# A transformer layer with eight experts: one expert's weights split inside the slot loop, unread matmuls, and a norm applied by ScalarE alone

**Trace summary.** The page is one execution under the profiler, slowest core; times in us unless marked ns, Lnnn a source line. Parts: engine busy times, 40 slices in busy tenths (PEclk is TensorE's granted clock), DMA queues, the critical chain, the costliest instruction groups (busy, mean ns, idle before and its releaser), DMA issues. The chain is left out here.

```text
span 307.5 us, 9653 instructions
## 1 busy us (share of the span) xinstructions
PE 255.5 (83%) x3844; PEld 235.2 (76%) x3844; DVE 217.5 (71%) x497; ACT 134.7 (44%) x311; POOL 103.8 (34%) x208
## 2 busy tenths in 40 slices
PE   1999959988779689959766736999999999999864
PEld 1997857976568578759755635999999999988754
DVE  0388653768447667996679992699977677767876
ACT  1233442444622246441311452885576556754400
POOL 4011000020000101000256721466888687887400
PEclk9999965999859669965796555999999999999989
DMA  7997400000500005040611676211122112210423
GB/s 256 406 396 280 182 4 4 2 4 2 182 4 2 4 2 181 3 176 11 217 36 72 200 270 221 85 43 56 44 64 64 51 44 64 65 31 28 127 93 102
DMA packets 15035, 31.37 MB, mean 102 GB/s; under 512 B 2056, under 2 KB 11856, under 8 KB 13968
## 3 DMA queue, kind: packets, MB, share of 16 engines
q1 hardware_dynamic: 12112, 23.67, 22.5%
q0 software_dynamic: 1728, 4.20, 3.9%
q10 hardware_dynamic: 1152, 2.90, 2.5%
HBM read 22.95 MB, written 7.81 MB: 100 GB/s over the span
## 5 line engine op out<-in xcount | busy, mean ns | idle before, releaser
L1323 PE MATMUL psum<-wr,h_hi 128*128 (+1 forms) x138 | 43.3, 375 | 5.3 <-DVE y_out L988 4.3
L452 POOL TENSOR_TENSOR rstd<-var_eps,minus_half 128x4 f32<-128x4 f32 (+2 forms) x7 | 7.8, 1112 | 116.4 <-DVE var_eps L721 68.9
L1294 PE MATMUL psum<-wr,xg_hi 128*128 (+1 forms) x138 | 40.6, 348 | 0.0
L1325 PE MATMUL psum<-wr,h_lo 128*128 (+1 forms) x138 | 34.9, 253 | 0.0
L1294 PE MATMUL psum<-wr,xg_lo 128*128 (+1 forms) x92 | 31.5, 342 | 0.0
L1323 PEld LDWEIGHTS psum<-wr,h_hi 128*128 128x128 f32 x138 | 26.2, 190 | 6.5 <-issue 6.4
L1028 DVE TENSOR_TENSOR h_lo<-h,h_hi 128x384 fp32r<-128x384 f32 x46 | 26.8, 619 | 5.7 <-POOL h_hi L506 5.5
L1197 PE MATMUL psum<-V,St 32*32 32x17 f32 x1536 | 20.7, 198 | 11.9 <-issue 11.2
L528 POOL DMA_INDIRECT xs<-X,slots x16 | 18.1, 1131 | 32.8 <-DVE X L917 28.8
L1197 PEld LDWEIGHTS psum<-V,St 32*32 32x32 f32 x1536 | 18.8, 130 | 12.9 <-issue 11.7
L515 POOL DMA_INDIRECT ys<-y_out,slot_row x20 | 23.0, 1152 | 11.4 <-DVE y_out L988 5.4
(11 more groups left out here) (189 smaller groups left out, 644.9 us busy)
## 6 DMA issues: line engine op xcount, KB each, us to landing
raw_e<-in_w_exp SPq DMA_DIRECT2D x7, 1344.0 KB, 6.8
xg<-xs SPq DMA_DIRECT2D x23, 136.0 KB, 2.1
patches<-in_xT SPq DMA_DIRECT2D x3, 768.0 KB, 10.9
raw_small<-in_wqkv SPq DMA_DIRECT2D x2, 896.0 KB, 8.7
ys<-blank SPq DMA_DIRECT2D x1, 1536.0 KB, 11.6
final<-ys SPq DMA_DIRECT2D x8, 192.0 KB, 3.8
raw_e<-in_w_exp ACTq DMA_DIRECT2D x1, 1344.0 KB, 6.2
patches<-in_xT SPq DMA_DIRECT2D x2, 384.0 KB, 5.9
```

The source lines that it names most:

```text
L1294: ins = nc.tensor.matmul(o, x[:, b, s], w_cols(e, part * HID + half * HALFH, HALFH), start=(j == 0), stop=(j == 4))
L1323: nc.tensor.matmul(acc[:, 0:2 * D], h_hi[:, b, s], w_cols(e, at, 2 * D), start=(c == 0), stop=False, skip_group_check=True)
L1325: ins = nc.tensor.matmul(acc[:, 0:D], h_lo[:, b, s], w_cols(e, at, D), start=False, stop=(c == HC - 1), skip_group_check=True)
```

**Starting point.**

| what | us |
|---|---|
| time, median of 3 runs | 310.07 (309.43 to 312.85) |
| the profiled execution: its own time / its span | 309.24 / 307.5 |
| PE busy | 255.5 (83%) |
| DVE busy | 217.5 (71%) |
| ACT busy | 134.7 (44%) |
| POOL busy | 103.8 (34%) |

**Computes.**

```python
h = tok(x)                                                  # patches @ W + b + position
h = h + attn(layernorm(h))                                  # 12 heads of 16, 16 tokens an image
z = layernorm(h)
xn = layernorm(z) * norm1_w + norm1_b
z = z + proj(softmax(q @ k.T * scale) @ v)                  # q, k, v from xn
xn2 = layernorm(z) * norm2_w + norm2_b
logits = xn2 @ w_gate                                       # 8 experts
gates = softmax(top_k(logits, 2))
moe = sum over e of gate[e] * (gelu(xn2 @ W1[e] + b1[e]) @ W2[e] + b2[e])
out = h + z + moe
```

**Patch.** It does the following. Expert 6 is no longer split in the front list: its load comes behind the first two slot reads on SyncE's queue, and both its rounding and its subtraction are done in the slot loop (with those of expert 7). Four `lowd` stages are put earlier or later in the list, and `owner` ahead of `scat.4`; the bias of the later slots (`b1_more`) is computed in the first two turns of the loop. For the two norms with weight and bias ScalarE writes both halves of `xt32`; VectorE rounds and subtracts (before, VectorE computed `xt32` and ScalarE the rounded values, from PSUM both). TensorE gets matmuls whose result nobody reads, of 512 columns: 14 ahead of four stages and 20 ahead of the first slot. GpSimd adds half of the answers at the end. SyncE writes five of the eight blocks of empty rows, ScalarE three.

```diff
+IDLE = {"proj.1.1.0": 2, "proj.1.1.1": 2, "gate.1": 4, "gate.2": 6}
+IDLE_SLOTS = 20
 FRONT = """
...
-    soft.1.6 lowd.5.1 soft.1.7 norm.1.2 flip.1.3 gate.0 mix.1.6 lowd.5.2 turn.3.1.0 lift.3.1.0 route.0 high.6
-    mix.1.7 scat.0 norm.1.3 rest.2 rest.3 proj.1.1.0 turn.3.1.1 lift.3.1.1 ln.4.1.0 proj.1.1.1 turn.4.1.0 scat.1
-    lift.4.1.0 ln.4.1.1 rest.0 rest.1 gate.1 turn.4.1.1 lowd.6.0 lift.4.1.1 route.1 scat.2 lowd.6.1 scat.3 gate.2
-    keep.0 high.7 lowd.6.2 route.2 bias.0 keep.1 bias.1 high.8 lowd.7.0 scat.4 lowd.7.1 scat.5 owner.0 hold.0
-    lowd.7.2 scat.6 scat.7
+    soft.1.6 lowd.5.1 soft.1.7 norm.1.2 flip.1.3 lowd.5.2 gate.0 mix.1.6 turn.3.1.0 lift.3.1.0 route.0 high.6
+    mix.1.7 scat.0 norm.1.3 lowd.6.0 lowd.6.1 rest.2 rest.3 proj.1.1.0 turn.3.1.1 lift.3.1.1 ln.4.1.0 proj.1.1.1
+    turn.4.1.0 scat.1 lift.4.1.0 ln.4.1.1 rest.0 rest.1 gate.1 turn.4.1.1 scat.2 lift.4.1.1 route.1 scat.3 gate.2
+    keep.0 route.2 lowd.6.2 bias.0 keep.1 high.7 bias.1 owner.0 scat.4 lowd.7.0 lowd.7.1 scat.5 hold.0 lowd.7.2
+    scat.6 scat.7
 """
-LOOP_HIGH = (2, 3)
+LOOP_HIGH = (1, 2, 3, 4)
+LOOP_LOW = (2, 3, 4, 4, 5, 6)
+SP_EMPTIES = 5
...
 # SyncE
-            for e in range(2, 7):
+            for e in range(2, EXPERTS - LOOP_LOWS):
                 sp.wait_ge(exp_lo, LOW_PARTS * (e - 1))
                 load_expert(e)
-            empty_rows(sp, range(0, EXPERTS // 2))
+            empty_rows(sp, range(0, SP_EMPTIES))
             sp.wait_ge(preset, 16 * (EXPERTS + 1))
             sp.wait_ge(scattered, 16 * 2 * TILES)
             load_slots(0)
             load_slots(1)
+            sp.wait_ge(exp_lo, LOW_PARTS * (EXPERTS - 3))
+            load_expert(EXPERTS - 2)
             for t in range(2, SLOT_TILES):
...
 # GpSimd, behind its loop over the slots
+            for p in range(TILES // PAIR // 2, TILES // PAIR):
+                pool.wait_ge(ld_y[p], 32)
+                s = slice(2 * p, 2 * p + 2)
+                for k in range(2):
+                    nc.gpsimd.tensor_tensor(R[:, s, :], R[:, s, :], final[:, k, s, :], ALU.add).then_inc(pool_added, 1)
...
 # ScalarE, lift of the two norms with weight and bias
-                            if m == 0:
-                                act.wait_ge(main_out, AFFINE[stage[1:]] + 1)
-                            ins = nc.scalar.activation(hi[:, g, s], psum[:, m, s], ACT.Identity, scale=scale, bias=bias)
+                            nc.scalar.activation(xt32[:, m, s], psum[:, m, s], ACT.Identity, scale=scale, bias=bias) \
+                                .then_inc(turn_hi, 1)
...
 # VectorE, the same lift
-                            ins = nc.vector.tensor_scalar(xt32[rows:P, m, s], psum[rows:P, m, s], scale, bias,
-                                                          ALU.mult, ALU.add)
+                        link(nc.vector.tensor_copy(xt_hi[:, g, s], xt32[:, 0, s]))
+                        nc.vector.tensor_tensor(xt_lo[:, g, s], xt32[:, 0, s], xt_hi[:, g, s].bitcast(F32), ALU.subtract)
+                        link(nc.vector.tensor_copy(xt_tail[:, g, s], xt32[:, 1, s]))
+                        ins = nc.vector.tensor_tensor(tail, xt32[TAIL:P, 1, s], tail.bitcast(F32), ALU.subtract)
...
 # VectorE, loop over the slots: b1_more moved here from owner, in two steps
+                if k < 2:
+                    more_bias(k)
-                if 1 <= k <= LOW_PARTS * LOOP_LOWS:
-                    split_expert_lo(EXPERTS - LOOP_LOWS + (k - 1) // LOW_PARTS, (k - 1) % LOW_PARTS)
-            add_answers(2)
-            add_answers(3)
+                for i in range(LOW_PARTS * LOOP_LOWS):
+                    if LOOP_LOW[i] == k:
+                        split_expert_lo(EXPERTS - LOOP_LOWS + i // LOW_PARTS, i % LOW_PARTS)
...
 # TensorE
+            def idle(n, bank):
+                pe.wait_ge(exp_lo, LOW_PARTS)
+                for _ in range(n):
+                    nc.tensor.matmul(bank, ones[:, :], weights(0, 0, 512), start=True, stop=True)
...
+                if unread:
+                    idle(unread, take_ring((*stage, 0) if kind == "gate" else stage))
...
+            ring_read(pe, ("route", LAST))
+            idle(IDLE_SLOTS, ring_bank(("route", LAST)))
             turn_slots(0)
             turn_slots(1)
```

More of the change, by code:

```diff
@@ L298, in vit_moe_kernel @@
         ring_free = [sem("ring_free0"), sem("ring_free1")]
-        turn_full, turn_hi, main_out, xt_ready = (sem(n) for n in ("turn_full", "turn_hi", "main_out", "xt_ready"))
+        turn_full, turn_hi, xt_ready = (sem(n) for n in ("turn_full", "turn_hi", "xt_ready"))
         o_ready, mask_ready, shift_ready, rows_ready = (sem(n) for n in (
@@ L314, in vit_moe_kernel @@
         ends_ready = sem("ends_ready")
-        owner_ready = sem("owner_ready")
+        owner_ready, spread_made = sem("owner_ready"), sem("spread_made")
         ld_xg = [sem("ld_xg0"), sem("ld_xg1")]
@@ L328, in vit_moe_kernel @@
         ld_y = [sem(f"ld_y{p}") for p in range(TILES // PAIR)]
-        summed, stored = sem("summed"), sem("stored")
+        summed, stored, pool_added = sem("summed"), sem("stored"), sem("pool_added")
         def ring_bank(key):
@@ L539, in _ @@
                     send_answers(k - 2)
+            added = 0
+            for p in range(TILES // PAIR // 2, TILES // PAIR):
+                pool.wait_ge(ld_y[p], 32)
+                s = slice(2 * p, 2 * p + 2)
+                for k in range(2):
+                    if k:
+                        pool.wait_ge(pool_added, added)
+                    nc.gpsimd.tensor_tensor(R[:, s, :], R[:, s, :], final[:, k, s, :], ALU.add).then_inc(pool_added, 1)
+                    added += 1
         def split_expert_hi(act, e, *layers):
@@ L618, in _ @@
                     act.wait_ge(turn_full, XT[stage[1:]] + 1)
-                    for m, hi in ((1, xt_tail), (0, xt_hi)):
-                        if j in (2, 4):
-                            if m == 0:
-                                act.wait_ge(main_out, AFFINE[stage[1:]] + 1)
-                            scale, bias = (col[:, j // 2 - 1, v, m:m + 1] for v in range(2))
-                            ins = nc.scalar.activation(hi[:, g, s], psum[:, m, s], ACT.Identity, scale=scale, bias=bias)
-                        else:
-                            ins = nc.scalar.activation(hi[:, g, s], psum[:, m, s], ACT.Copy)
-                        ins.then_inc(turn_hi, 1)
+                    if j in (2, 4):
+                        if AFFINE[stage[1:]]:
+                            act.wait_ge(xt_ready, max(XT[k] for k in AFFINE if AFFINE[k] < AFFINE[stage[1:]]) + 1)
+                        for m in range(2):
+                            scale, bias = (col[:, j // 2 - 1, v, m:m + 1] for v in range(2))
+                            nc.scalar.activation(xt32[:, m, s], psum[:, m, s], ACT.Identity, scale=scale, bias=bias) \
+                                .then_inc(turn_hi, 1)
+                        continue
+                    for m, hi in ((1, xt_tail), (0, xt_hi)):
+                        nc.scalar.activation(hi[:, g, s], psum[:, m, s], ACT.Copy).then_inc(turn_hi, 1)
                 elif kind == "qk":
@@ L667, in _ @@
                     act.wait_ge(setup, 13)
-                    empty_rows(act, range(EXPERTS // 2, EXPERTS))
+                    empty_rows(act, range(SP_EMPTIES, EXPERTS))
                 elif kind == "gate":
@@ L691, in _ @@
                 if k in LOOP_HIGH:
-                    split_expert_hi(act, EXPERTS - 1, LOOP_HIGH.index(k))
+                    i = LOOP_HIGH.index(k)
+                    split_expert_hi(act, EXPERTS - LOOP_LOWS + i // 2, i % 2)
         @block.vector
@@ L798, in _ @@
                     u = XT[stage[1:]]
-                    dve.wait_ge(turn_full, u + 1)
-                    sides = ((1, TAIL, xt_tail[TAIL:P, g, s], xt_tail[TAIL:P, g, s]), (0, 0, xt_lo[:, g, s], xt_hi[:, g, s]))
                     if j in (2, 4):
[L803 to L806, removed]
-                            ins = nc.vector.tensor_scalar(xt32[rows:P, m, s], psum[rows:P, m, s], scale, bias,
-                                                          ALU.mult, ALU.add)
[L809 to L816, removed]
+                        dve.wait_ge(turn_hi, 2 * u + 1)
+                        link(nc.vector.tensor_copy(xt_hi[:, g, s], xt32[:, 0, s]))
+                        nc.vector.tensor_tensor(xt_lo[:, g, s], xt32[:, 0, s], xt_hi[:, g, s].bitcast(F32), ALU.subtract)
+                        dve.wait_ge(turn_hi, 2 * u + 2)
+                        link(nc.vector.tensor_copy(xt_tail[:, g, s], xt32[:, 1, s]))
+                        tail = xt_tail[TAIL:P, g, s]
+                        ins = nc.vector.tensor_tensor(tail, xt32[TAIL:P, 1, s], tail.bitcast(F32), ALU.subtract)
+                    else:
+                        dve.wait_ge(turn_full, u + 1)
+                        for i, (m, rows, lo, hi) in enumerate(((1, TAIL, xt_tail[TAIL:P, g, s], xt_tail[TAIL:P, g, s]),
```

(27 more changed lines are left out.)

**After the run.** Faster: a run takes 1.1% less time than it did.

| | before | changed |
|---|---|---|
| time, median of 20 runs each, same comparison | 311.43 us (308.55 to 314.04) | 308.60 us (304.66 to 313.84) |
| ratio to before, 95% interval | | 0.989 (0.9854 to 0.9927) |
| the profiled execution: its own time / its span | 309.24 / 307.5 us | 307.24 / 305.3 us |
| PE, DVE, ACT, POOL busy | 255.5, 217.5, 134.7, 103.8 us | 256.3, 213.0, 133.9, 108.9 us |

The kernel is 1.1% faster by the ratio, about 3.4 us, and the medians lie 2.8 us apart; 4.2 us were forecast. Times of one and the same kernel spread by some 3%, so a ratio leaves out the executions more than 1.5% above the fastest of their kernel, which are many for some kernels and none for others; medians of all executions therefore stand beside the ratios. No single span is taken here for a time.

The account below looks back on a forecast made before the run. The end was taken as set by the hand-over, waiting for the last scattered row, and the loop, which TensorE fills. Terms: 1.5 + 2.5 + 1.5 + 1.7 - 2.5 - 0.5 = 4.2 us less, 305.8 us, range 301.5 to 310.

Parts of the forecast that it names:

- The clock: First slot's ten up matmuls: unread matmuls in the waits hold the clock up, 3.26 to 1.77 us, a gain of 1.5 us.
- The rival named in the prediction: Slot loop: both expert loads hold slot 2 back some 7 us, clock falls, VectorE lags; about 311 us, no separate chance.
- The landing of the last scatter: Hand-over: without expert 6's load the last scatter lands in about 3.3 us instead of 5.85, 2.5 us less.
- The routing: Before the last eight scatters: shorter VectorE lift and subtractions moved away bring the second wave's routing earlier, 1.5 us gained.
- GpSimd's additions at the end: End: GpSimd takes four of VectorE's 0.57 us additions off the last chain; of 2.3 us about 1.7 shows.
- The stall for slot 2: Slot loop: slot 2's read waits behind expert 6's load on SyncE's queue; TensorE stalls, 2.5 us given back.
- VectorE's added work in the loop: First turns of the slot loop: VectorE's added work may cost 0.5 us.

**Why the prediction was nearly right in sum, and off in several of its terms.**

**The main cause.** The kernel became 1.1% faster because of the unread matmuls: they bring TensorE's clock to the upper of its two levels (2.4 GHz) where the rest of the change would leave it at the lower one (1.2 GHz). The rest of the change without them took 1.005 times the kernel before (1.001 to 1.009; by the medians 1.002), with them 0.989 (0.985 to 0.993; by the medians 0.991): they are worth 1.1 to 1.6%, 3.5 to 5 us. In the traces they raise the granted clock of the routing (from the first sum behind the last projection to the first of the last eight scatters) from 0.74 to 1.00, and that of the first five slots (from the first slot reads to the turn of slot 5) from 0.63 to 0.98; these stretches go from 16.20 and 22.06 us to 14.95 and 17.98. In the hand-over between the two, from the first of those scatters to the first slot reads, the mean clock is 0.61 even so; the 20 matmuls at its end bring it up before the first slot.

As the traces read, the later load of expert 6 makes them worth this much. It shortens the hand-over (16.17 us in the kernel before and 15.88 with the load alone put back, 12.39 in the changed kernel) and then keeps slot 2 or 3 waiting. Without unread matmuls that wait comes while the clock is still low: two slots' ten up matmuls take over 3.2 us each, where the kernel before had this for one slot and took 16.84 us for five. The kernel before with the same unread matmuls took 0.999 (0.992 to 1.006): a gain of the same size is not found there, a smaller one is not excluded (0.994 by the medians). How much is gained differs from trace to trace. In three traces that have all unread matmuls and the later load the first five slots took 17.98, 19.86 and 21.69 us, and all from the start of that routing to the end of the kernel 151.08, 154.20 and 154.33; in the kernel before this was 155.70, without unread matmuls 157.08.

Forecast were 4.2 us less and 305.8 us, in a range of 301.5 to 310; 3.4 us less by the ratio, 2.8 by the medians, and 308.6 us were measured. The forecast counted from 310.07 us for the kernel before, which took 311.43 in this comparison. Term by term:

- **The clock, 1.5 us: too small as the price of the unread matmuls.** It was priced as the first slot's ten up matmuls, 3.26 against 1.77 us, and these did become 1.84. But that counts the clock only where the kernel before had lost it. The change makes a new wait at which it would have been lost again, and the unread matmuls are worth the loss that they prevent there and in the routing: 3.5 to 5 us in all. The rival named in the prediction (a stall of some 7 us behind the two loads in which the clock falls, 311 us) came near this where they were taken away: 311.94 us, but with a wait of 1.99 us and a clock that was low already. Neither place alone shows the gain. With the 20 ahead of the slots alone the kernel took 1.016 (1.003 to 1.030; four executions, 1.004 by the medians), with the 14 in the front list alone 0.999 (0.994 to 1.003). The 20 also cost something that was not counted: they end 1.4 us after slot 0 has landed. With expert 6's load put back in front they ended too early instead: TensorE waited 1.62 us for slot 0, and the first slot's ten up matmuls took 3.4 us again.
- **The landing of the last scatter, 2.5 us: right.** From its start to the slot reads it was 5.92 us and became 3.47. With expert 6's load put back in front it was 6.94, and the hand-over 15.88 us. Not foreseen: the eight scatters also start closer together, within 8.92 instead of 10.25 us. This is not the load's doing, as with the load back in front it was 8.94.
- **The routing, 1.5 us: about right in size, not by the cause named alone.** The stretch is 1.19 us shorter, and one subtraction of 0.95 us no longer stands in it behind the projection. But VectorE's shorter work did not shorten it by itself: without the unread matmuls the projection's second sum came 1.26 us later than before, waiting for TensorE, and the stretch was 16.20 us against 16.14. Nor did the unread matmuls on the kernel before (16.16). It takes both.
- **GpSimd's additions at the end, 1.7 us: the step failed.** The end, from VectorE's first multiply for the answers that go by matmul, is 1.44 us shorter in the changed kernel's trace (17.51 us), but it took 18.19 to 19.39 us in five others with the same code there, against 18.95 before. With these additions given back to VectorE it was 17.58 us, and that kernel took 0.979 (0.967 to 0.992; four executions), which shows no loss. GpSimd's four additions took 5.57 us, and beside them two of VectorE's took 2.62 instead of 1.15 us. The Trainium skill, "GPSIMD Engine Reference", section "8. Key points", says that GpSimd shares its SBUF interfaces with VectorE, with contention where VectorE's instruction has two inputs in SBUF; the trace agrees, 2.62 against 1.15 us. What sets the length of the end was not tried. In four of the five longer ones TensorE's last matmuls ran at the lower clock, 0.41 instead of 0.27 us for 192 columns, and VectorE's last sums waited for them.
- **The stall for slot 2, 2.5 us: about the right size, but not by the order of one queue alone.** TensorE waited 1.39 us for slot 3 in the changed kernel's trace, and 2.0 to 2.9 us for slot 2 in four others that have the later load. The prediction blamed the order in one queue; the read of slot 2 also goes out only when slot 0 has been turned, 3.0 us behind the load in the changed kernel. On ScalarE's queue the load delayed even slot 0 (4.7 instead of 2.2 us), TensorE waited 1.52 and 1.59 us, and the kernel took 1.001 (0.995 to 1.007). The reads and the loads share the DMA.
- **VectorE's added work in the loop, 0.5 us: not settled.** The loop behind slot 5 is 0.65 us longer in the changed kernel's trace, but without the unread matmuls, with the same work, it was only 0.10 longer.

That the sum came out near is in part luck. What the unread matmuls prevent was left out on both sides of it, as a cost of the moved load and as a gain of the matmuls, and the 1.7 us at the end were counted for a cause that shows no gain.

**What stays open.** Whether moving expert 6 pays at all: with its load in front and the rest as changed the kernel took 0.993 (0.987 to 0.999), which overlaps 0.989. That it is the moved load, and no other part of the change, that makes the unread matmuls worth so much, is read from the traces; expert 6 in front without unread matmuls was not tried. And open are 2.4 us that the changed kernel's profiled execution had lost before the routing begins. There TensorE waits for nothing that the profile shows in the same small matmuls of the attention (before 2.21 us, changed 4.57, and 1.83 to 5.49 in the others; the 5.49 is the kernel before with the unread matmuls alone); this may also be the spread of the times, but no run tested it.

**What to carry to other kernels.**

Price matmuls that nobody reads by the clock that would be lost in the kernel as changed, not by the slow stretch of the kernel as it is: here they were worth 1.1 to 1.6% in the one, while in the other no gain was clear of the noise. Look at when they end: here they held up the first slot by 1.4 us where they ran too long, and where they ended 1.62 us too early the clock was low again. A large load moved out of one critical hand-over lands on the next small reads, and another queue did not help here; look at what those reads release. Before giving GpSimd two-input work to relieve VectorE, look for two-input work of VectorE that would run beside it. And do not take the gain of a stretch from one trace: the end that was 1.4 us shorter in one was 0.7 to 1.9 us longer than that in five others with the same code.

**What the runs showed of the hardware.**

- A slot read of 136 KB landed 2.2 us after its issue in the changed kernel, and 4.7 us after it where a load of 1344 KB had been started beside it on another queue.
- TensorE began the slots at the lower clock after a wait of 5.56 us for the first slot in the kernel before (0.52 us for a matmul of 384 columns), and rose to the upper within the first slot's up matmuls (0.34 us); where another wait of 1.99 us came behind that up, it rose two slots later, in the third up.
- Beside GpSimd's two-input additions VectorE's additions took 1.3 us each instead of 0.57, in six traces. Its comparison of 1,024 columns took 2.04, 2.04 and 1.85 us where GpSimd had begun 0.14 to 0.25 us before it, and 1.22 us, as alone, in the three traces where they began together.
